# Swin block pair on one core: GpSimd subtracts the mean itself, the negation on VectorE goes, and the norm statistics stand in rings of four

## The chip, the cores and the metric

The kernel runs on one core of one Trainium2 chip. The metric is the device time of one execution in microseconds (us), the median of several runs. The five engines are named as in the profile: PE (TensorE, with its weight loads PEld), DVE (VectorE), ACT (ScalarE), POOL (GpSimd) and SP (the DMA queue's engine).

## The reference

The input is 32 images of 192 channels and 32 x 32 pixels. Two Swin blocks follow one another. Each block normalises every token over its 192 channels, rolls the image, runs window attention (windows of 8 x 8 tokens, 12 heads of 16), projects, adds the residual, normalises again, and runs an MLP with 768 hidden values, GELU and a second residual. What the change touches is the normalisation:

```python
def _layernorm(x, g, b, eps=1e-05):
    mu = x.mean(-1, keepdims=True)
    var = ((x - mu) ** 2).mean(-1, keepdims=True)
    return (x - mu) * jax.lax.rsqrt(var + eps) * g + b

xn = _layernorm(x, norm1_g, norm1_b)
...
x = shortcut + jnp.roll(xs, shift=(SS, SS), axis=(1, 2))
h = _layernorm(x, norm2_g, norm2_b)
h = jax.nn.gelu(h @ fc1_w + fc1_b, approximate=False)
x = x + (h @ fc2_w + fc2_b)
```

The first block rolls inside a mask and has a relative position bias; the second has neither.

## The kernel before, in words

**Tiles.** A tile is 128 tokens, two windows, on 128 partitions. An image has 8 tiles and each passes through two blocks, so there are 32 x 8 x 2 = 512 steps. They are ordered in 128 groups of four (`group_order`), which alternate between the first block of one image and the second block of an earlier one.

**Software pipeline.** Every engine runs the same outer loop, `run(slot)`, with slots s = -6 ... 525, and in slot s it works on several steps at once: statistics of norm1 for step s + 6, its aggregation and normalisation for s + 5, the query and key product for s + 3, scores and softmax for s, the value-weighted sum for s - 2, projection, residual and norm2 for s - 3. The MLP runs per group of four steps, 8 slots behind. `place` = 0 to 3 is the slot's position in it: in place 0 TensorE computes the hidden tiles 0 to 3 (L581), in place 1 the tiles 4 and 5 and, at its end, the first of four output products (L594); places 1 to 3 hold the others. The order within a slot is written out by hand on each engine and is the order of its queue; engines meet through semaphores alone (`ge(name, n)` waits until `name` has counted step n). Every matrix operand is kept as a 16-bit high part and a 16-bit remainder.

**Hidden tiles.** For each of the 6 hidden tiles of a group ScalarE computes GELU (L719), GpSimd copies it to 16 bits (`hidden_hi`, L1133), VectorE subtracts to get the remainder (`hidden_lo`, L964), and TensorE's output product waits for the remainder of tile 5. GpSimd copies tiles 0 to 3 at the end of place 0's slot, and 4 and 5 in place 1's slot, between the remainders of norm1 (L1126) and norm2 (L1111) and the mask. VectorE subtracts tiles 0 and 1 in place 0, and 2 to 5 in place 1.

**Normalisation, what the change touches.** VectorE's `statistics` (L884) and `mean_variance` (L890) leave mean and variance of a step's tokens in `mv`, one slot for norm1 (`which` = 0) and one for norm2 (`which` = 1), in a ring of two steps. `centre` (L903, L904) serves norm1 of step m = s + 5 and norm2 of step m - 8 = s - 3 together: it writes the negated means into `nmean` and variance plus epsilon into `vare`. GpSimd's `scale` (L1070) raises `vare` to the power -0.5 into `rstd`. `normalise` (L1077) then computes (x + nmean) * rstd three times a step: twice in `apply1` (once to 16 bits, once in full) and once in `apply2`. So `nmean`, `vare` and `rstd` are what GpSimd reads, and `mv` is read by VectorE alone; the waits that keep the ring safe (`hi1`, `ln1`, `ln2`) stand in `centre`. `mean_variance` waits only for the statistics. In the VectorE slot the norm1 aggregation comes first, ahead of the reciprocal of the softmax sums (L937), `o_norm` (L944) and the row maximum (L926); the norm2 aggregation comes after `v_lo` (L920), and `centre` after it, ahead of `p_lo` (L931), `qk_lo` (L910) and the residuals (L951). In the GpSimd slot `scale`, `apply1` and `apply2` come last but for place 0's four hidden copies.

TensorE's waits that the prediction speaks of: the first hidden product of place 0 waits for the exponential (ACT L705); `shift_scores` (L527) waits for the row maximum; the output product (L594) waits for the remainder of hidden tile 5.

Of the kernel before, what the change touches and what calls it, by code (L numbers as in the profile page):

```python
# [37 lines left out]
F32 = mybir.dt.float32  # L38
F16 = mybir.dt.float16
BF16 = mybir.dt.bfloat16  # L40
ALU = mybir.AluOpType
# [26 lines left out]
SLABS = SIDE // WS  # L68
QK = 3
AHEAD = 8  # L70
LATE = 8
# [69 lines left out]
def swin_program(nc, x, layers, rel_bias, ident_in, q_mask_in, k_mask_in, out):  # L141
    H2 = C // 2
    with ExitStack() as ctx:
# [50 lines left out]
        bn6 = sb("bn6", [128, 2, 2, 6], F32)  # L194
        mv = sb("mv", [128, 2, 2, 2], F32)
        nmean = sb("nmean", [128, 2, 2], F32)
        vare = sb("vare", [128, 2, 2], F32)
        rstd = sb("rstd", [128, 2, 2], F32)
        half = sb("half", [128, 1], F32)
# [585 lines left out]
        def _(dve):  # L785
# [85 lines left out]
            def slot(s):  # L871
# [14 lines left out]
                def mean_variance(n, which):  # L886
                    a = "12"[which]
                    ge(f"bn{a}a", n)
                    dve.nop(nofuse=True)
                    v.bn_aggr(mv[:, n % 2, which, :], bn6[:, which, n % 2, :]).then_inc(S["bn" + a], 1)  # L890

                def centre(m):

                    r = m % 2
                    if live(m):
                        ge("bn1", m)
                    if live(m - 8):
                        ge("bn2", m - 8)
                    ge("hi1", m - 2)
                    ge("ln1", m - 2)  # L900
                    ge("ln2", m - 10)
                    dve.nop(nofuse=True)
                    v.tensor_scalar(nmean[:, r, :], mv[:, r, :, 0], -1.0, None, ALU.mult)  # L903
                    v.tensor_scalar(vare[:, r, :], mv[:, r, :, 1], EPS, None, ALU.add).then_inc(S["centred"], 1)  # L904
# [107 lines left out]
        def _(pool):  # L1012
# [39 lines left out]
            def slot(s):  # L1052
# [13 lines left out]
                def scale(m):  # L1066

                    ge("centred", m)
                    pool.nop(nofuse=True)
                    g_.tensor_tensor(rstd[:, m % 2, :], vare[:, m % 2, :], half[:, :].broadcast_to([128, 2]), ALU.pow)\  # L1070
                        .then_inc(S["rstd"], 1)

                def normalise(n, which, dst, done):

                    r = n % 2
                    m = dst.shape[-1]
                    g_.tensor_scalar(dst, stream(n, which)[:, 0:m], nmean[:, r, which:which + 1],  # L1077
                                     rstd[:, r, which:which + 1], ALU.add, ALU.mult).then_inc(S[done], 1)

# [139 lines left out]
```

## Time and profile before

| | |
|---|---|
| runs | 4229.83, 4226.32, 4231.19 us |
| median | 4229.83 us |
| the profiled execution | span 4229.7 us, the only time that its page gives |
| granted TensorE clock, mean over the span | 0.999 of full speed |
| steps, groups | 512, 128 |
| DMA, mean over the span | 100 GB/s |

The page gives the busy share of each engine, the waits name what an engine waited for and for how long in total, the list of groups gives for each line the busy time, the mean time of one instruction and the idle time just ahead of it, and the timeline gives instructions with their start in us from the span's start. Instructions of one engine may overlap in these records: the next can start before the last one's end. A line's count such as x512 is over the whole span.

### The profile page before, as it was taken

How to read it: one execution, taken by the hardware profiler on the slowest of the kernel's cores; microseconds unless marked ns; L12 is line 12 of the kernel's file. 1: busy time of each engine (PE TensorE's matmuls, PEld its weight loads, DVE VectorE, ACT ScalarE, POOL GpSimd, SP SyncE). 2: the span in 40 equal slices, each digit the busy share in tenths (PEclk: the TensorE clock that was granted, in tenths of full speed). 3: DMA queues.
4: the chain of work that ended last, by engine and by line, in shares of the span. 5: the costliest groups of instructions: out<-in, count | busy, mean ns of one | idle time of the engine just before them, and what ended most of it. 6: DMA issues, size and time to landing. Idle time of an engine off the chain costs nothing. (4 is left out here: it accounts for less than half of the span.)

```text
span 4229.7 us, 174430 instructions
## 1 busy us (share of the span) xinstructions
PE 3910.8 (92%) x65872; PEld 2873.4 (68%) x65872; DVE 3431.5 (81%) x9093; ACT 2718.6 (64%) x5921; POOL 3089.0 (73%) x6257
## 2 busy tenths in 40 slices
PE   3999999999999999999999999999999999999998
PEld 2667667766766776676676677667667766666765
DVE  6888888888888888888888888888888888888885
ACT  1666666666666666666666666666666666666665
POOL 4777777777777777777777777777777777777774
PEclk9999999999999999999999999999999999999999
DMA  4644545545554454555546455455544545554543
GB/s 101 109 92 103 102 98 100 103 101 97 104 101 97 103 103 98 102 100 103 97 102 103 98 100 105 100 99 103 104 94 104 101 98 101 100 105 95 95 98 62
DMA packets 1545149, 421.03 MB, mean 100 GB/s; under 512 B 1441782, under 2 KB 1542522, under 8 KB 1544316
## 3 DMA queue, kind: packets, MB, share of 16 engines
q1 hardware_dynamic: 1540732, 409.87, 49.6%
q8 instruction: 528, 8.65, 0.9%
q14 instruction: 305, 2.50, 0.2%
q10 hardware_dynamic: 3584, 0.01, 0.0%
HBM read 32.15 MB, written 25.17 MB: 14 GB/s over the span
## 5 line engine op out<-in xcount | busy, mean ns | idle before, releaser
L964 DVE TENSOR_TENSOR hid<-scaled,hid 128x512 f16<-128x512 f32 x768 | 677.7, 895 | 348.2 <-POOL hid L1133 328.1
L594 PE MATMUL bank<-w_fc,hid 128*128 128x192 f16 x9216 | 846.1, 246 | 106.1 <-DVE hid L964 104.7
L581 PE MATMUL ps_s<-xh,w_fc 128*128 128x512 f16 x3840 | 866.6, 379 | 70.6 <-ACT stage L705 67.8
L1070 POOL TENSOR_TENSOR rstd<-vare,half 128x2 f32<-128x2 f32 x520 | 361.3, 695 | 766.8 <-DVE vare L904 766.7
L594 PEld LDWEIGHTS bank<-w_fc,hid 128*128 128x128 f16 x9216 | 761.9, 98 | 195.0 <-DVE v_blk L920 169.6
L581 PEld LDWEIGHTS ps_s<-xh,w_fc 128*128 128x128 f16 x3840 | 355.8, 97 | 567.3 <-issue 109.6
L1133 POOL TENSOR_SCALAR hid<-scaled 128x512 f16<-128x512 f32 x768 | 562.9, 738 | 130.6 <-ACT scaled L719 129.2
L719 ACT ACTIVATE scaled<-ps_s,b_fc 128x512 f32<-128x512 f32 x768 | 529.5, 690 | 155.2 <-PE ps_s L581 121.0
L684 ACT ACTIVATE xs<-xn 128x192 f16<-128x192 f32 x512 | 184.8, 361 | 664.3 <-POOL xn L1077 664.3
L711 ACT ACTIVATE pt<-ps_t 128x768 f16<-128x768 f32 x512 | 415.3, 811 | 304.4 <-PE ps_t L538 301.4
L457 PE MATMUL bank<-w_qkv,xh 128*128 128x384 f16 x2560 | 501.8, 326 | 6.2 <-DMA xh<-xs 3.6
L705 ACT ACTIVATE stage<-ps_s 128x768 f32<-128x768 f32 x512 | 416.1, 813 | 133.6 <-PE ps_s L527 133.6
L926 DVE TENSOR_REDUCE smax<-ps_s 128x12 bf16<-128x768 f32 x512 | 488.1, 953 | 16.3 <-PE ps_s L518 1.4
L931 DVE TENSOR_TENSOR pt<-ps_t,pt 128x768 f16<-128x768 f32 x512 | 489.5, 956 | 12.2
L691 ACT ACTIVATE qk<-bank 128x384 f16<-128x384 f32 x1024 | 449.8, 500 | 10.7 <-PE bank L457 10.5
L700 ACT ACTIVATE v_blk<-bank 64x192 f16<-64x192 f32 x1024 | 332.7, 325 | 138.5 <-PE bank L490 132.3
L538 PE MATMUL ps_t<-ident,stage 128*128 128x128 f32 x3072 | 420.1, 273 | 1.6 <-issue 1.4
L555 PEld LDWEIGHTS bank<-v_blk,pt 128*64 128x64 f16 x18432 | 333.5, 113 | 129.1 <-issue 96.1
L910 DVE SCALAR_TENSOR_TENSOR qk<-bank,qk 128x192 f16<-128x192 f32 x1024 | 315.5, 349 | 104.4 <-ACT qk L691 102.2
L555 PE MATMUL bank<-v_blk,pt 128*64 128x34 f16 x18432 | 384.0, 185 | 5.0 <-DVE pt L931 4.7
L457 PEld LDWEIGHTS bank<-w_qkv,xh 128*128 128x128 f16 x2560 | 245.1, 97 | 180.7 <-DVE x_tok L951 7.0
L920 DVE SCALAR_TENSOR_TENSOR v_blk<-bank,v_blk 64x192 f16<-64x192 f32 x1024 | 357.5, 349 | 7.1
(113 smaller groups left out, 7192.9 us busy)
## 6 DMA issues: line engine op xcount, KB each, us to landing
x_img<-in_x_dram SPq DMA_DIRECT2D x256, 96.0 KB, 2.2
out_dram<-y_img SPq DMA_DIRECT2D x256, 96.0 KB, 2.0
xh<-xs SPq DMA_TRANSPOSE x520, 2.5
qkt<-qk SPq DMA_TRANSPOSE x512, 3.3
ot<-os SPq DMA_TRANSPOSE x512, 2.3
stage<-in_L_conv_fc_w_dram SPq DMA_DIRECT2D x2, 384.0 KB, 4.3
stage<-in_L_conv_w_fc_dram SPq DMA_DIRECT2D x2, 384.0 KB, 4.2
stage<-in_L_conv_qkv_w_dram SPq DMA_DIRECT2D x2, 288.0 KB
```

Of the source, the lines that this page charges most:

```text
L457: last = mm(dst, blocks[:, blk, :], w[:, part, n0:n1], start=(i == 0), stop=(i == 4 and bias is None))
L538: last = nc.tensor.transpose(ps_t[:, g // 3, (g % 3) * TOK:(g % 3 + 1) * TOK], p_tok[:, n % 2, g].rearrange("p a k -> p (a k)"), ident[:, :])
L555: last = mm(ps_o[rows, g * 2 * VW:(g + 1) * 2 * VW].rearrange("p (a d) -> p a d", a=2), pt[:, n % 2, ps, g, rows], v_blk[:, n % 2, vs, :, ...
L581: last = mm(ps_s[:, u % 2, :].rearrange("p (a t) -> p a t", a=GROUP), w_fc1[layer][:, part, m * 128:(m + 1) * 128], xh[:, p % 2 * GROUP:(p ...
L594: mm(bank[:, 0:C], hid16[:, hs, m, tok], w_fc2[layer][:, ws, m, :], start=(m == 0 and i == 0), stop=False)
L691: last = copy(qk[:, n % QK, i * HEADS:(i + 1) * HEADS, places, :], src.broadcast_to([128, HEADS, 2, HD]), ACT.Copy, scale=UNSCALE)
L705: nc.scalar.activation(p_tok[:, n % 2].rearrange("p g a k -> p a g k"), ps_s[:, :, 0:PAIRS * WIN].rearrange("p a (g k) -> p a g k", g=PAIR ...
L719: nc.scalar.activation(hid[:, u % 4, :], ps_s[:, u % 2, :], ACT.Gelu, bias=b_fc1[layer][:, m:m + 1], scale=UNSCALE).then_inc(S["gelu"], 1)
L926: v.tensor_reduce(smax[:, n % 2], ps_s[:, :, 0:PAIRS * WIN].rearrange("p a (g k) -> p a g k", g=PAIRS), AX.X, ALU.max).then_inc(S["max_don ...
L931: v.tensor_tensor(pt[:, n % 2, 1].rearrange("p (b g) t -> p b (g t)", b=2), ps_t[:, :, 0:3 * TOK], pt[:, n % 2, 0].rearrange("p (b g) t -> ...
L964: v.tensor_tensor(hid16[:, 1, m, :], hid[:, u % 4, :], hid16[:, 0, m, :], ALU.subtract)\
L1133: g_.tensor_scalar(hid16[:, 0, m, :], hid[:, u % 4, :], 1.0, 0.0, ALU.mult, ALU.add)\
```

## The change

The mean is no longer negated. `normalise` reads it from `mv` and subtracts it; `nmean` is gone. Since GpSimd now reads `mv`, the ring of `mv` is what its reads have to leave before it is written again: `mv`, `vare` and `rstd` become rings of four steps (`NORMS`), `mean_variance` gets waits for the normalisations of four steps earlier (two more waits for norm1, one more for norm2), and the waits in `centre` go from two steps back to four.

```diff
--- before.py
+++ after.py
@@ -67,6 +67,7 @@
 REGIONS = 4
 SLABS = SIDE // WS
 QK = 3
+NORMS = 4
 AHEAD = 8
 LATE = 8
 
@@ -192,10 +193,9 @@
             .rearrange("p (a g k) -> p a g k", a=2, g=PAIRS)
         x_tok = sb("x_tok", [128, 3 * TILES, C], F32)
         bn6 = sb("bn6", [128, 2, 2, 6], F32)
-        mv = sb("mv", [128, 2, 2, 2], F32)
-        nmean = sb("nmean", [128, 2, 2], F32)
-        vare = sb("vare", [128, 2, 2], F32)
-        rstd = sb("rstd", [128, 2, 2], F32)
+        mv = sb("mv", [128, NORMS, 2, 2], F32)
+        vare = sb("vare", [128, NORMS, 2], F32)
+        rstd = sb("rstd", [128, NORMS, 2], F32)
         half = sb("half", [128, 1], F32)
         spare = sb("spare", [1, 2], F32)
         xn = sb("xn", [128, 2, 2, C], F32)
@@ -886,21 +886,23 @@
                 def mean_variance(n, which):
                     a = "12"[which]
                     ge(f"bn{a}a", n)
+                    ge("ln" + a, n - NORMS)
+                    if which == 0:
+                        ge("hi1", n - NORMS)
                     dve.nop(nofuse=True)
-                    v.bn_aggr(mv[:, n % 2, which, :], bn6[:, which, n % 2, :]).then_inc(S["bn" + a], 1)
+                    v.bn_aggr(mv[:, n % NORMS, which, :], bn6[:, which, n % 2, :]).then_inc(S["bn" + a], 1)
 
                 def centre(m):
 
-                    r = m % 2
+                    r = m % NORMS
                     if live(m):
                         ge("bn1", m)
                     if live(m - 8):
                         ge("bn2", m - 8)
-                    ge("hi1", m - 2)
-                    ge("ln1", m - 2)
-                    ge("ln2", m - 10)
+                    ge("hi1", m - NORMS)
+                    ge("ln1", m - NORMS)
+                    ge("ln2", m - NORMS - 8)
                     dve.nop(nofuse=True)
-                    v.tensor_scalar(nmean[:, r, :], mv[:, r, :, 0], -1.0, None, ALU.mult)
                     v.tensor_scalar(vare[:, r, :], mv[:, r, :, 1], EPS, None, ALU.add).then_inc(S["centred"], 1)
 
                 def qk_lo(n):
@@ -1067,15 +1069,15 @@
 
                     ge("centred", m)
                     pool.nop(nofuse=True)
-                    g_.tensor_tensor(rstd[:, m % 2, :], vare[:, m % 2, :], half[:, :].broadcast_to([128, 2]), ALU.pow)\
+                    g_.tensor_tensor(rstd[:, m % NORMS, :], vare[:, m % NORMS, :], half[:, :].broadcast_to([128, 2]), ALU.pow)\
                         .then_inc(S["rstd"], 1)
 
                 def normalise(n, which, dst, done):
 
-                    r = n % 2
+                    r = n % NORMS
                     m = dst.shape[-1]
-                    g_.tensor_scalar(dst, stream(n, which)[:, 0:m], nmean[:, r, which:which + 1],
-                                     rstd[:, r, which:which + 1], ALU.add, ALU.mult).then_inc(S[done], 1)
+                    g_.tensor_scalar(dst, stream(n, which)[:, 0:m], mv[:, r, which, 0:1],
+                                     rstd[:, r, which:which + 1], ALU.subtract, ALU.mult).then_inc(S[done], 1)
 
                 def apply2(n):
```

## Rows read from the trace of the kernel before

**Rows 1.** busy time, share of the span and instructions of each engine

```profile
PE 3910.8 (92%) x65872; PEld 2873.4 (68%) x65872; DVE 3431.5 (81%) x9093; ACT 2718.6 (64%) x5921; POOL 3089.0 (73%) x6257
```

**Rows 2.** waits of TensorE: engine, line, waited for, us, times, longest

```profile
PE bank L594 <- DVE hid L964: 104.7, 128, 2.6
PE ps_s L581 <- ACT stage L705: 67.8, 124, 0.6
PE ps_s L527 <- DVE smax L926: 62.3, 129, 1.1
```

**Rows 3.** timeline of ScalarE, then TensorE, places 0 and 1

```profile
2002.48 0.80 ACT L705 ACTIVATE stage<-ps_s 128x768 f32<-128x768 f32 x1
...
2008.08 0.69 ACT L719 ACTIVATE scaled<-ps_s,b_fc 128x512 f32<-128x512 f32 x1 [0.53 <-PE ps_s L581]
...
2013.76 0.50 PE L527 MATMUL ps_s<-smax,neg_ident 128*128 128x384 bf16 x2 [0.70 <-DVE smax L926]
...
2015.86 1.65 PE L594 MATMUL bank<-w_fc,hid 128*128 128x192 f16 x18 [0.79 <-DVE hid L964]
```

**Rows 4.** timeline of VectorE, places 0 and 1

```profile
2003.09 0.17 DVE L903 TENSOR_SCALAR nmean<-mv 128x2 f32<-128x2 f32 x1
2003.16 0.16 DVE L904 TENSOR_SCALAR vare<-mv 128x2 f32<-128x2 f32 x1
...
2006.57 0.69 DVE L964 TENSOR_TENSOR hid<-scaled,hid 128x512 f16<-128x512 f32 x1 [2.25 <-POOL hid L1133]
...
2009.05 1.98 DVE L964 TENSOR_TENSOR hid<-scaled,hid 128x512 f16<-128x512 f32 x2
...
2011.61 0.95 DVE L964 TENSOR_TENSOR hid<-scaled,hid 128x512 f16<-128x512 f32 x1 [0.30 <-POOL hid L1133]
...
2012.76 0.94 DVE L926 TENSOR_REDUCE smax<-ps_s 128x12 bf16<-128x768 f32 x1
...
2015.02 0.69 DVE L964 TENSOR_TENSOR hid<-scaled,hid 128x512 f16<-128x512 f32 x1
```

**Rows 5.** timeline of GpSimd, places 0 and 1

```profile
2003.47 0.69 POOL L1070 TENSOR_TENSOR rstd<-vare,half 128x2 f32<-128x2 f32 x1 [1.11 <-DVE vare L904]
...
2006.89 1.43 POOL L1133 TENSOR_SCALAR hid<-scaled 128x512 f16<-128x512 f32 x2 [0.43 <-ACT scaled L719]
2008.92 0.62 POOL L1133 TENSOR_SCALAR hid<-scaled 128x512 f16<-128x512 f32 x1 [0.60 <-ACT scaled L719]
2009.50 0.98 POOL L1126 TENSOR_TENSOR xs<-xn,xs 128x191 f16<-128x191 f32 x1
2010.45 1.06 POOL L1133 TENSOR_SCALAR hid<-scaled 128x512 f16<-128x512 f32 x1
```

**Rows 6.** groups of VectorE: busy us, mean ns, idle before

```profile
L890 DVE BATCH_NORM_AGGREGATE mv<-bn 128x2 f32<-128x6 f32 x1024 | 183.6, 179 | 53.4 <-DVE bn L884 1.8
...
L903 DVE TENSOR_SCALAR nmean<-mv 128x2 f32<-128x2 f32 x520 | 88.3, 170 | 38.8 <-issue 2.0 <-POOL xn L1077 0.6
```

**Rows 7.** durations in ns, min/median/max: L964 (VectorE), L1126 (GpSimd)

```profile
L964 DVE TENSOR_TENSOR hid<-scaled,hid x768: 673/957/1148, 147.1 to 4215.0; 128x512 f16<-128x512 f32 x192
...
L1126 POOL TENSOR_TENSOR xs<-xn,xs x512: 547/554/986, 83.2 to 4144.5; 128x191 f16<-128x191 f32 x171
```

**Rows 8.** the chain that ended last, in order of time: start, us

```profile
4200.88 0.16 DVE nmean L903
```

**Rows 9.** timeline of VectorE, place 2

```profile
2022.09 0.36 DVE L951 SCALAR_TENSOR_TENSOR x_tok<-bank,x_tok 128x192 f32<-128x192 f32 x1 [0.56 <-PE bank L596]
2022.37 0.17 DVE L903 TENSOR_SCALAR nmean<-mv 128x2 f32<-128x2 f32 x1
```

**Rows 10.** group of GpSimd, the norm2 normalisation of the second block

```profile
L1077 POOL TENSOR_SCALAR xn<-x_tok,nmean,rstd 128x192 f32<-128x192 f32 (+1 forms) x512 | 256.6, 511 | 1.9 <-POOL rstd L1070 1.9
```

## The prediction

> **What bounds the kernel now.** I read the busy shares first. TensorE is busy for 92% of the span, VectorE 81%, GpSimd 73% [rows 1], so TensorE's 318.9 us of idleness (4229.7 - 3910.8) is the most that a change on another engine can give back. The waits of TensorE name its owners: 104.7 us for VectorE's last hidden remainder (C below), 67.8 us for ScalarE's exponential (A), 62.3 us for VectorE's row maximum (B), 124 to 129 times each [rows 2]. That is 234.8 us, once per group of four steps (there are 128); nearly all the rest lies before the first MLP. So a step costs 4229.7 / 512 = 8.3 us because TensorE works through it, and the change has to shorten A, B or C.
>
> Then I followed one group in the timeline, from the step in which the hidden products start (place 0) into the next (place 1). The hidden tiles 0 to 5 are each copied by GpSimd (L1133) and then subtracted by VectorE (L964).
> - A ends with the exponential, 2002.48 + 0.80 us [rows 3]. It is followed by VectorE's negation at 2003.09 [rows 4], so the negation of this step comes too late to matter to it.
> - B and C end with the row maximum (2012.76 + 0.94) and with the remainder of tile 5 (2015.02 + 0.69) [rows 4]; TensorE resumes at 2013.76 and 2015.86 [rows 3]. Both stand on a line of VectorE work that starts at 2011.61, and ahead of it VectorE sat idle for 0.30 us, waiting for GpSimd's copy of tile 4 [rows 4].
> - That copy ended at 2010.45 + 1.06 = 2011.51, at the end of a GpSimd line that starts with the copy of tile 3 at 2008.92, after 0.60 us of idleness that ScalarE's GELU ended [rows 5]; and the GELU itself had waited 0.53 us for TensorE [rows 3].
>
> So the path is TensorE, GELU, GpSimd (tile 3, norm1 remainder, tile 4), VectorE, TensorE. The mean, the variance and the normalisation have no place on it.
>
> **The change, part by part.**
>
> **1. The negation goes.** 520 instructions of 170 ns make 88.3 us of busy time [rows 6]. But the next instruction starts 0.07 us after it (2003.09 and 2003.16), while the negation still runs [rows 4]: they overlap, so what is freed is 0.07 to 0.08 us a step, 520 x 0.075 = 39 us of VectorE, and the variance reaches GpSimd 0.075 us earlier. I take 0.075 us, from the starts, since it is what the next instruction sees.
> The Trainium skill (VectorE: DVE Perf Modes, section "The DRAIN you can't avoid") says that the next VectorE operation does not start before the pipe of the last has emptied, though another section of the page excepts operations that are not held; by the plain rule the freed time would be 88 us. The two starts 0.07 us apart speak against it here.
>
> What of the 0.075 us lies on a path? In place 0 GpSimd waited 1.11 us for the variance [rows 5], and then has in one line the power, three normalisations and the copy of tile 0, whose end VectorE awaits for 2.25 us [rows 4]. So tile 0's remainder moves up by 0.075 us, and the remainders behind it by at most that. There it ends: the copy of tile 3 starts when its GELU is there. What the earlier VectorE could still do is to leave GpSimd alone sooner. The two engines slow each other in this stretch: the remainder takes 673 ns at least and 957 at the median, the norm1 remainder on GpSimd 554 at the median and 986 at most [rows 7]. Here tile 3's copy ends at 9.54 (in us from 2000), and then remainder 2, norm1 remainder, remainder 3 and copy 4 end one after another up to 11.51: four turns in 1.97 us, 0.49 each, an alternation. Remainder 2 is issued at 9.05, when copy 3 is already under way (8.92) [rows 4, 5]. Moved up by 0.075 it comes at 8.98, still behind 8.92, so the turns stay the same. Even with 0.13 us, where remainder 2 would go first, the turns are remainder 2, copy 3, norm1 remainder, remainder 3, copy 4, and copy 4 ends within about 0.05 us of where it does. So the gain in B and C is zero; the cover is the GELU's lateness. If that cover went, the gain would be 0.075 us a group.
>
> In the steps of the other places TensorE waits for none of this, and VectorE's earlier start ends in its next wait for a product or a tile. Outside the steady part the normalisation is on the path: in some eight steps of the start, 8 x 0.075 = 0.6 us, and once in the chain that ended last, where the negation stands with 0.16 us [rows 8], worth 0.075 to 0.16. Together 0.7 us.
>
> **2. Three added waits a step on VectorE** (two ahead of the first aggregation, one ahead of the second). What they wait for, normalisations four steps back, was done some 4 x 8.3 us earlier, so none blocks. Their own price: ahead of an aggregation with its one wait and its empty instruction VectorE is idle 53.4 us over 1024, 52 ns each, and ahead of the negation with up to five waits 38.8 over 520, 75 ns [rows 6], which is (75 - 52) / 4 = 6 ns a wait. And where the aggregation lies further back, the negation starts at 2022.37, 0.08 us before the residual in front of it ends (2022.09 + 0.36), with the same five waits passed [rows 9]: a satisfied wait can cost nothing. The bounds are 0 and 52 ns, so 0 to 156 ns a step; I take 6 ns, nearest to what five waits show. Behind the waiting aggregation stand the reciprocal of the sums and, in place 1, remainder 4. That one is idle for 0.30 us waiting for copy 4 [rows 4], so even 2 x 52 ns are covered; without the cover it would be 0.1 us x 128 = 13 us. The wait ahead of the second aggregation comes after remainder 5 (2015.02), which has ended C. On the path: zero.
>
> **3. Subtract for add on GpSimd**, three normalisations a step of 511 ns [rows 10], 0.5 us each in place 0. The operand is one number per partition as before. The trace has no two-step instruction that subtracts a column, so I bound it: below 0 (nothing excludes a gain, but it would be covered like part 1), above by the power, the slowest thing GpSimd does here, 0.69 us for two elements [rows 5], so 0.18 us more each, 0.55 us in place 0. Copy 3 has 0.60 us of idleness in front of it, and 0.43 us stand ahead of copy 1 in the same line, 1.03 us together [rows 5], so the upper bound too is covered in this trace. I take zero, since the two operations are alike in operands and length.
>
> **4. Rings of four.** The wait ahead of the variance is for two steps earlier in the old kernel and four in the new; of the idle time ahead of the negation the old ones account for 0.6 us, once [rows 6], so nothing is gained. No DMA and no entry of any queue is moved.
>
> Sum: 0 in the steady part, -0.7 us at the ends. The profiled execution spans 4229.7 us; the median of the runs, 4229.83, lies 0.1 above it, so both give **4229.1 us**.
>
> **The rivals.**
> - **The gain carries through (faster).** If each group's GpSimd line really begins at the variance, 0.075 us are gained per group: 128 x 0.075 = 9.6 us, 4220. For it: VectorE's 2.25 us of waiting for the line behind the variance. Against it: copy 3's 0.60 us. If VectorE were the bound in every step it would be 39 us, 4191; 81% busy speaks against that. Chance 0.16, of which the second has 0.02.
>  By the DRAIN rule of the Trainium skill the same carrying would give 128 x 0.17 = 22 us, 4208; as the starts contradict it, I give that case 0.01 of these 0.16.
> - **The subtracting normalisation is slow (slower).** Its place is place 0, between the power and copy 0. It decides from 1.03 / 3 = 0.34 us more for each, 0.85 instead of 0.51: then copy 3 starts late and B and C with it. At double the length, 3 x 0.51 = 1.53 us, 0.50 us pass the cover: 128 x 0.50 = 64 us, 4294. For it: GpSimd's times differ widely with the operation (0.69 us for two elements). Against it: the rows of its other forms lie at 0.55 us and below for this size when undisturbed. Chance 0.06.
> - **The added waits are dear and uncovered (slower).** 13 us, as above, 4243. Against it: the 0.30 us. Chance 0.05.
> - That the change does nothing at all to VectorE's load can be left out: the instruction is gone from the text.
>
> **How the numbers follow.** A difference of 0.2%, 8.5 us, is about what a measurement of this kernel can tell from none. No change: 0.73, and it is the forecast, 4229. Faster by over 0.2%: 0.16. Slower by over 0.2%: 0.11. The forecast's own range is about 4224 to 4232 (the three runs spread over 4226.3 to 4231.2, and a few hundredths of a microsecond a group may move in the turns). The wider range takes in the carried gain, down to 4219, and half of the price of dear waits, up to 4237; the slow rivals, 0.11, and the full bound by VectorE are left out.
>
> **What would show it.** Right: VectorE's busy time falls by about 88 us in the list of groups and the variance's idle time stays near 40; GpSimd's wait for the variance stays within some 40 us of 767, with the normalisations still at 0.51 to 0.52 us; TensorE's three waits stay within 5 us of 105, 68 and 62. Wrong: if waits B and C shrink by 5 us each or more, the GpSimd line was bound by the variance; if the normalisations lengthen by over 0.34 us, or idle time of over 0.1 us stands ahead of each aggregation, a slow rival holds.

## The result and the profile after

The changed kernel takes **4530.73 us** (median; 4528.15 to 4532.54), the kernel before 4230.51 beside it: a ratio of 1.0709, with a 95% interval of 1.0694 to 1.0724. That is 300 us slower, and outside the forecast's range. The profiled execution took 4532.54 us with a span of 4530.7. Of all runs below, one execution, of the last experiment, fell into a slow state of the chip (4381.34 us, with a low granted clock in the last two of the 40 slices of its span); its time is left out, but it is the one that was profiled, and its waits are used.

Busy time of each engine, of the changed kernel (against [rows 1]):

```profile
PE 3940.1 (87%) x65872; PEld 2894.4 (64%) x65872; DVE 3390.0 (75%) x8573; ACT 2728.0 (60%) x5921; POOL 3967.5 (88%) x6257
```

GpSimd went from 73% to 88% with the same 6257 instructions, and is now busier than TensorE. VectorE fell by 41 us, and that bought nothing; 23 of the 41 are not the negation but its hidden remainders, which got shorter (L966, 654.4 us in all, against 677.7 in the kernel before). The cause stands in the list of GpSimd's groups (busy us, mean ns | idle before, released by):

```profile
L1135 POOL TENSOR_SCALAR hid<-scaled 128x512 f16<-128x512 f32 x768 | 643.3, 855 | 8.8 <-ACT scaled L719 8.5
L1079 POOL TENSOR_SCALAR xn<-x_tok,mv,rstd 128x192 f32<-128x192 f32 (+1 forms) x512 | 520.7, 1026 | 1.9 <-POOL rstd L1072 1.9
...
L1079 POOL TENSOR_SCALAR xs<-x_new,mv,rstd 128x191 f16<-128x191 f32 x256 | 266.8, 1042 | 53.1 <-POOL rstd L1072 53.1
```

The normalisation takes 1026 to 1042 ns where it took 511 [rows 10] for the first of them. The change swapped one operation in it, add for subtract.

The waits of TensorE, against [rows 2]:

```profile
PE ps_s L527 <- DVE smax L928: 198.0, 129, 2.0
PE ps_s L581 <- ACT stage L705: 174.1, 126, 1.8
PE bank L594 <- DVE hid L966: 102.3, 125, 2.6
PE bank L457 <- DMA ot<-os: 26.1, 34, 2.0
```

Wait B (L527, the row maximum) grew from 62.3 to 198.0 us, wait A (L581, the exponential) from 67.8 to 174.1, and a new one for the attention output's DMA came with 26.1 (before it was 1.8); wait C (L594) is as it was. Together 135.7 + 106.3 + 24.3 - 2.4 = 264 us of the 301 in span. Another 29 us are TensorE's own busy time (3940.1 against 3910.8). The clock has most of that: its mean over the span is 0.994 of full speed instead of 0.999, which makes some 23 us (an estimate: 0.006 x 4530.7 - 0.001 x 4229.7). In the stretches below (span, then PE, PEld, DVE, ACT, POOL busy with their counts, the granted clock, DMA share and GB/s) it falls behind two waits of TensorE, of 1.58 us for the row maximum (it ends at 1226.83) and of 0.79 us for the remainder of tile 5; the output product that follows takes 2.88 us, where it took 1.65 [rows 3].

```profile
1228.00:1232.00 4.00, 3.21 (x22) 2.98 (x22) 2.50 (x7) 1.05 (x3) 3.36 (x6) 0.64 0.63 147
1232.00:1236.00 4.00, 4.00 (x105) 3.38 (x104) 3.07 (x9) 1.71 (x5) 3.37 (x7) 0.93 0.13 29
```

```profile
1228.93 2.88 PE L594 MATMUL bank<-w_fc,hid 128*128 128x192 f16 x18 [0.79 <-DVE hid L966]
```

How GpSimd's lateness reaches TensorE is read from one group's timeline. GpSimd first, from the power in place 0 to the copy of hidden tile 4 in place 1 (start, us; answers to [rows 5]):

```profile
2009.77 0.71 POOL L1072 TENSOR_TENSOR rstd<-vare,half 128x2 f32<-128x2 f32 x1 [0.37 <-DVE vare L906]
2010.69 1.04 POOL L1079 TENSOR_SCALAR xs<-x_new,mv,rstd 128x191 f16<-128x191 f32 x1 [0.21 <-POOL rstd L1072]
...
2013.72 3.35 POOL L1135 TENSOR_SCALAR hid<-scaled 128x512 f16<-128x512 f32 x4
...
2017.99 1.05 POOL L1135 TENSOR_SCALAR hid<-scaled 128x512 f16<-128x512 f32 x1
```

Before, the copy of tile 1 waited 0.43 us and that of tile 3 0.60 us for their GELU [rows 5]. Now all four copies run back to back at 2013.72, with no idle time ahead of any. VectorE's first remainder waits 3.83 us for them where it waited 2.25 [rows 4]:

```profile
2014.44 1.02 DVE L966 TENSOR_TENSOR hid<-scaled,hid 128x512 f16<-128x512 f32 x1 [3.83 <-POOL hid L1135]
```

ScalarE is the second way. Its queue has the 16-bit copy of the norm2 tile (L684) at the head of the slot, and that waits 3.37 us for the third normalisation, where it waited 1.86 (first line, of the kernel before); the values' copy, the transposed copy and the exponential stand behind it:

```profile
2000.21 0.36 ACT L684 ACTIVATE xs<-xn 128x192 f16<-128x192 f32 x1 [1.86 <-POOL xn L1077]
```

```profile
2007.25 0.36 ACT L684 ACTIVATE xs<-xn 128x192 f16<-128x192 f32 x1 [3.37 <-POOL xn L1079]
...
2007.73 0.65 ACT L700 ACTIVATE v_blk<-bank 64x192 f16<-64x192 f32 x2
2008.41 0.81 ACT L711 ACTIVATE pt<-ps_t 128x768 f16<-128x768 f32 x1
2009.12 0.81 ACT L705 ACTIVATE stage<-ps_s 128x768 f32<-128x768 f32 x1
```

TensorE's first hidden product then waits 1.66 us for that exponential, and in place 1 it waits 1.60 us for the row maximum, where it waited 0.70 [rows 3]:

```profile
2010.07 6.77 PE L581 MATMUL ps_s<-xh,w_fc 128*128 128x512 f16 x30 [1.66 <-ACT stage L705]
...
2021.30 0.50 PE L527 MATMUL ps_s<-smax,neg_ident 128*128 128x384 bf16 x2 [1.60 <-DVE smax L928]
```

### The profile page after: what moved, and what is told of

Read it like the earlier page. It is cut to its first block and busy times, and to the rows that moved or that the text cites. A ratio compares the mean times of both kernels' runs of the same rounds, so it can differ in the third digit from the quotient of the medians.

```text
span 4530.7 us, 174414 instructions
## 1 busy us (share of the span) xinstructions
PE 3940.1 (87%) x65872; PEld 2894.4 (64%) x65872; DVE 3390.0 (75%) x8573; ACT 2728.0 (60%) x5921; POOL 3967.5 (88%) x6257
## 5 line engine op out<-in xcount | busy, mean ns | idle before, releaser
L966 DVE TENSOR_TENSOR hid<-scaled,hid 128x512 f16<-128x512 f32 x768 | 654.4, 865 | 568.6 <-POOL hid L1135 563.8
L581 PE MATMUL ps_s<-xh,w_fc 128*128 128x512 f16 x3840 | 866.6, 379 | 176.2 <-ACT stage L705 174.1
L594 PE MATMUL bank<-w_fc,hid 128*128 128x192 f16 x9216 | 864.3, 249 | 103.9 <-DVE hid L966 102.3
L684 ACT ACTIVATE xs<-xn 128x192 f16<-128x192 f32 x512 | 184.7, 361 | 1272.9 <-POOL xn L1079 1272.9
L594 PEld LDWEIGHTS bank<-w_fc,hid 128*128 128x128 f16 x9216 | 776.5, 99 | 196.6 <-DVE v_blk L922 167.2
L581 PEld LDWEIGHTS ps_s<-xh,w_fc 128*128 128x128 f16 x3840 | 355.6, 97 | 673.2 <-issue 218.9
L1072 POOL TENSOR_TENSOR rstd<-vare,half 128x2 f32<-128x2 f32 x520 | 370.9, 713 | 356.8 <-DVE vare L906 356.7
L1135 POOL TENSOR_SCALAR hid<-scaled 128x512 f16<-128x512 f32 x768 | 643.3, 855 | 8.8 <-ACT scaled L719 8.5
L1079 POOL TENSOR_SCALAR xn<-x_tok,mv,rstd 128x192 f32<-128x192 f32 (+1 forms) x512 | 520.7, 1026 | 1.9 <-POOL rstd L1072 1.9
L922 DVE SCALAR_TENSOR_TENSOR v_blk<-bank,v_blk 64x192 f16<-64x192 f32 x1024 | 361.6, 353 | 118.0 <-ACT v_blk L700 110.6
L527 PE MATMUL ps_s<-smax,neg_ident 128*128 128x384 bf16 x1024 | 253.1, 329 | 198.1 <-DVE smax L928 198.0
```

Of the source, the lines that this page charges most:

```text
L581: last = mm(ps_s[:, u % 2, :].rearrange("p (a t) -> p a t", a=GROUP), w_fc1[layer][:, part, m * 128:(m + 1) * 128], xh[:, p % 2 * GROUP:(p ...
L594: mm(bank[:, 0:C], hid16[:, hs, m, tok], w_fc2[layer][:, ws, m, :], start=(m == 0 and i == 0), stop=False)
L966: v.tensor_tensor(hid16[:, 1, m, :], hid[:, u % 4, :], hid16[:, 0, m, :], ALU.subtract)\
L1079: g_.tensor_scalar(dst, stream(n, which)[:, 0:m], mv[:, r, which, 0:1], rstd[:, r, which:which + 1], ALU.subtract, ALU.mult).then_inc(S[do ...
L1135: g_.tensor_scalar(hid16[:, 0, m, :], hid[:, u % 4, :], 1.0, 0.0, ALU.mult, ALU.add)\
```

## The experiments

Times of a single run are named as such; the others are medians beside runs of the kernel before on the same chip. Line numbers differ by a few between the kernels.

### 1. The operation alone, turned back

```diff
-                                     rstd[:, r, which:which + 1], ALU.subtract, ALU.mult).then_inc(S[done], 1)
+                                     rstd[:, r, which:which + 1], ALU.add, ALU.mult).then_inc(S[done], 1)
```

> The changed kernel, with add in place of subtract as the first operation of the normalisation; the mean is still read from mv (the kernel computes (x + mean) * rstd, so the centring has the wrong sign). Theory PAIR (the operation pair subtract, multiply is what takes 1.03 us on GpSimd): the normalisations go back to 0.51 to 0.52 us and the time to 4226 to 4232 us, since the negation, the rings and the waits are worth 0 to 1 us on the path. Theory OPERAND (a column of mv is dearer to read than a column of nmean): the normalisations stay at 1.03 us and the time at 4531. Theory WAITS (rings and added waits cost): normalisations at 0.52 us, time well above 4240.

Measured: **4227.56 us** (10 runs) against 4231.77 (19 runs), ratio 0.9989 (0.9980 to 0.9999). The normalisation, from the list of GpSimd's groups, and TensorE's waits:

```profile
L1079 POOL TENSOR_SCALAR xn<-x_tok,mv,rstd 128x192 f32<-128x192 f32 (+1 forms) x512 | 255.1, 508 | 1.9 <-POOL rstd L1072 1.9
```

```profile
PE bank L594 <- DVE hid L966: 104.7, 128, 2.6
PE ps_s L527 <- DVE smax L928: 62.2, 130, 1.1
PE ps_s L581 <- ACT stage L705: 58.8, 107, 0.6
```

All 300 us are gone with one operation, with the mean still read from `mv`, the rings and waits in place and the negation away. Theory PAIR holds, OPERAND and WAITS fall. In its times, though not in its result (the mean has the wrong sign), this run also is the change as it was meant, and shows what negation, rings and waits are worth together: 4 us, 0.1%, at the edge of what can be told. (Wait A is not shorter for it: behind the 58.8 us the same product waits 11.1 us for the DMA of the tokens, 69.9 together against 67.8.)

### 2. The operation alone, put into the kernel before

```diff
-                    v.tensor_scalar(nmean[:, r, :], mv[:, r, :, 0], -1.0, None, ALU.mult)
+                    v.tensor_scalar(nmean[:, r, :], mv[:, r, :, 0], 1.0, None, ALU.mult)
...
-                                     rstd[:, r, which:which + 1], ALU.add, ALU.mult).then_inc(S[done], 1)
+                                     rstd[:, r, which:which + 1], ALU.subtract, ALU.mult).then_inc(S[done], 1)
```

> The kernel before, with the factor -1 of the negation made +1 and GpSimd subtracting nmean: rings of two, no added waits, nmean as the operand, and the result is the reference's. Theory PAIR: normalisations at 1.02 to 1.04 us and the time 4525 to 4540 us, as in the changed kernel. Theory OPERAND: 0.52 us and 4230. Theory WAITS: 0.52 us or at least under 4300.

Measured: **4543.72 us** (single run), with the normalisation at the long duration and `nmean` as its operand:

```profile
L1077 POOL TENSOR_SCALAR xn<-x_tok,nmean,rstd 128x192 f32<-128x192 f32 (+1 forms) x512 | 519.2, 1023 | 1.9 <-POOL rstd L1070 1.9
```

That is 4 us above the expected range, and 13 above the changed kernel. So the pair of operations is sufficient as well as necessary.

### 3. Which pairs are dear

A first table stood in GpSimd's prologue.

```diff
+            link(g_.memset(xn[:, :, :, :].rearrange("p a b c -> p (a b c)"), 1.0))
+            for _ in range(2): link(g_.tensor_scalar(xn[:, 0, 0, 0:192], xn[:, 0, 1, 0:192], xn[:, 1, 0, 0:1], xn[:, 1, 1, 0:1], ALU.add, ALU.mult))
+            for _ in range(2): link(g_.tensor_scalar(xn[:, 0, 0, 0:192], xn[:, 0, 1, 0:192], xn[:, 1, 0, 0:1], xn[:, 1, 1, 0:1], ALU.subtract, ALU.mult))
...
```

> The kernel before, with 22 more instructions on GpSimd in the prologue, eleven forms of the two-operation instruction, each twice, on 192 or 64 elements of a scratch tile, each waited for by the next. Theory PAIR: add, multiply 0.50 to 0.53 us for 192 elements; subtract, multiply 1.01 to 1.05; if the cost is in the subtraction as such, every form that subtracts is near 1.03 (multiply, subtract; subtract, add) and those without are near 0.52 (multiply, add; add, add; max, multiply); if only a few pairs have a quick program, then max, multiply or add, add are near 1.03 too. The extra is per element if 64 elements cost 0.17 us more and not 0.5. Numbers in the instruction instead of columns: 0.35 for add, multiply. Theory OPERAND: subtract, multiply at 0.52. The whole kernel: longer by 10 to 25 us through the prologue.

It was of little use: VectorE was folding weights at the same time, and one and the same form took 591 and 692 ns, or 1175 and 1672. The kernel as a whole took 4230.41 us (single run), so the prologue hid 22 instructions, against what was expected. The same table at the end, after the last residual, when VectorE is idle, with 13 forms:

```diff
+            pool.wait_ge(S["resid2"], TOTAL)
...
+            for _ in range(3): link(g_.tensor_scalar(xn[:, 0, 0, 0:192], xn[:, 0, 1, 0:192], xn[:, 1, 0, 0:1], xn[:, 1, 1, 0:1], ALU.add, ALU.mult))
...
```

> The kernel before, with a table of two-operation instructions on GpSimd at the end, after the last residual, when VectorE is idle: each form three times, each instruction waited for by the next; the table in the prologue ran beside VectorE's work and mixed its effects in. Theory PAIR, first form (a subtraction is dear): add, multiply 0.50 to 0.53 us for 192 elements, multiply, add the same, multiply, multiply and add, add and max, multiply too; every form with a subtraction 1.0 to 1.06. Second form (only few pairs have a quick program): add, add, multiply, multiply or max, multiply are also at 1.0 or more. In both, the extra is per element: for 64 elements subtract, multiply takes 0.15 to 0.2 us more than add, multiply. The whole kernel: some 25 to 40 us longer, all at its end.

The lines are, in order: with columns as operands and 192 elements add, multiply; subtract, multiply; multiply, add; multiply, subtract; subtract, add; add, add; multiply, multiply; max, multiply; then 64 elements of add, multiply; subtract, multiply; multiply, add; then 192 elements with numbers in the instruction, add, multiply and subtract, multiply (min/median/max in ns):

```profile
L1168 POOL TENSOR_SCALAR xn<-xn x3: 500/501/501, 4222.8 to 4224.0; 128x192 f32<-128x192 f32 x3
L1169 POOL TENSOR_SCALAR xn<-xn x3: 1005/1011/1015, 4224.6 to 4226.8; 128x192 f32<-128x192 f32 x3
L1170 POOL TENSOR_SCALAR xn<-xn x3: 501/501/502, 4227.9 to 4229.1; 128x192 f32<-128x192 f32 x3
L1171 POOL TENSOR_SCALAR xn<-xn x3: 1006/1006/1015, 4229.7 to 4231.9; 128x192 f32<-128x192 f32 x3
L1172 POOL TENSOR_SCALAR xn<-xn x3: 1006/1006/1016, 4233.0 to 4235.2; 128x192 f32<-128x192 f32 x3
L1173 POOL TENSOR_SCALAR xn<-xn x3: 1004/1005/1009, 4236.3 to 4238.5; 128x192 f32<-128x192 f32 x3
L1174 POOL TENSOR_SCALAR xn<-xn x3: 501/501/503, 4239.7 to 4240.9; 128x192 f32<-128x192 f32 x3
L1175 POOL TENSOR_SCALAR xn<-xn x3: 1001/1001/1022, 4241.5 to 4243.7; 128x192 f32<-128x192 f32 x3
L1176 POOL TENSOR_SCALAR xn<-xn x3: 392/392/393, 4244.8 to 4245.8; 128x64 f32<-128x64 f32 x3
L1177 POOL TENSOR_SCALAR xn<-xn x3: 579/579/584, 4246.2 to 4247.6; 128x64 f32<-128x64 f32 x3
L1178 POOL TENSOR_SCALAR xn<-xn x3: 393/394/395, 4248.3 to 4249.3; 128x64 f32<-128x64 f32 x3
L1179 POOL TENSOR_SCALAR xn<-xn x3: 350/350/350, 4249.8 to 4250.6; 128x192 f32<-128x192 f32 x3
L1180 POOL TENSOR_SCALAR xn<-xn x3: 855/856/857, 4251.1 to 4252.9; 128x192 f32<-128x192 f32 x3
```

It is the second form of the theory. Three pairs take 501 ns: add, multiply; multiply, add; multiply, multiply. The five others that were tried take 1001 to 1011, those without a subtraction too (add, add and max, multiply). So it isn't the subtraction that is slow: the pair is outside a small set of quick ones. The price is nearly all per element: 187 ns more for 64 elements (579 against 392) and 510 for 192, which is (510 - 187) / 128 = 2.5 ns an element. Columns as operands cost 150 ns over numbers in the instruction (501 against 350), and the step from quick to slow is the same there, 506 ns (856 against 350). The whole kernel came to 4256.05 us (single run).

### 4. What the slow pair costs by dose

One subtraction (norm2 only, as in the edit shown), and two (norm1 only, `which == 0`), in the kernel before; the mean then has the wrong sign in these normalisations. The last row of the table is the run of part 2.

```diff
-                                     rstd[:, r, which:which + 1], ALU.add, ALU.mult).then_inc(S[done], 1)
+                                     rstd[:, r, which:which + 1], ALU.subtract if which == 1 else ALU.add, ALU.mult).then_inc(S[done], 1)
```

> The kernel before, with subtract in place of add in one of the three normalisations of a step, the one of norm2 (its centring has the wrong sign); nothing else is changed, so GpSimd gets 0.51 us more a step, 2.05 us a group. Theory COVER OF PLACE 0 (what my forecast reckoned with: only what passes 1.03 us a step in place 0 costs time): 4230 us, no change. Theory WHOLE LINE (GpSimd's queue runs as one line from the variance of place 1 through places 2, 3 and 0, and what can be absorbed is its idle time there, some 5.4 us a group without the wait of place 1, which lies on the loop itself): 4228 to 4240 us. Theory PROPORTION (each added microsecond of GpSimd costs a fixed share, 300 us for 3 x 0.51): 4330 us.

> As the run with one, but subtract in the two normalisations of norm1 and add in that of norm2: 1.02 us more a step, 4.1 us a group. Theory COVER OF PLACE 0: 1.02 is just under 1.03, so 4230 us. Theory WHOLE LINE: 4.1 of some 5.4 us of cover, but not evenly spread over the places: 4235 to 4330 us, and less than two thirds of the 300 us. Theory PROPORTION: 4430 us.

From the waits of each run (us; the times are of single runs, that of the kernel before is a median):

| subtractions a step | time | wait A | wait B | wait C | GpSimd waits for variance | for GELU |
|---|---|---|---|---|---|---|
| none (before) | 4230.57 | 67.8 | 62.3 | 104.7 | 766.7 | 129.2 |
| one | 4261.81 | 73.1 | 84.3 | 104.9 | 623.5 | 58.6 |
| two | 4391.05 | 118.0 | 142.3 | 104.8 | 483.3 | 9.4 |
| three | 4543.72 | 174.1 | 201.0 | 103.9 | 377.8 | 8.6 |

The cover of place 0 falls: by it one and two would have been free, and they cost 31 and 160 us. PROPORTION falls too, since the first costs 31, the second 129 and the third 153. WHOLE LINE is right that the first costs least, but it put both too low (one at 10 us at most, measured 31; two at 100 at most, measured 160). One reason is in the starts: measured from the first hidden product of a group (medians over groups 4 to 123 of the trace), with one subtraction copy 0 starts at 2.95 us instead of 2.42, copy 3 still at 5.49, when its GELU is there, but it ends at 6.29 instead of 6.11. VectorE's remainders 0 and 1 start 0.5 and 0.7 us later and now overlap copies 2 and 3, and copy 4 ends at 8.26 instead of 8.08. The 0.18 us x 128 = 23 us are wait B's growth of 22.

### 5. ScalarE's queue

The changed kernel, in place 0 with the norm2 copy behind the values' copy:

```diff
-                if live(s - 4):
+                if live(s - 4) and place != 0:
                     norm2_hi(s - 4)
...
                 if live(s):
                     v_hi(s)
+                if live(s - 4) and place == 0:
+                    norm2_hi(s - 4)
```

> The changed kernel, with one thing moved on ScalarE: in place 0 the 16-bit copy of the norm2 tile, which waits for GpSimd's slow normalisation at the head of the queue, comes behind the copy of the values and no longer ahead of it. Theory SCALAR QUEUE (wait A grew from 68 to 174 us because the values' copy, the transposed copy and the exponential stand behind that wait): A falls by 0.3 to 0.5 us a group, to 110 to 140 us, and the time to 4475 to 4500 us. Rival LATE MAXIMUM (the exponential is late because VectorE's row maximum is): A stays at 174 and the time at 4531. Rival LINE (GpSimd's queue alone sets the period, A and B only share the slack out): A falls and B grows by the same, 4525 to 4535 us.

Measured: 4514.23 us (single run). TensorE's waits A and B:

```profile
PE ps_s L527 <- DVE smax L930: 220.7, 129, 2.1
PE ps_s L581 <- ACT stage L705: 96.5, 124, 1.1
```

A fell by 78 us, so SCALAR QUEUE is right on what made A grow, and LATE MAXIMUM falls. But the time fell by 17 only; it lies between the ranges of SCALAR QUEUE and LINE, and neither has it. As LINE says, B grew, but by 23 and not by the same. A new wait of TensorE for ScalarE's GELU (L504) has another 25 us, wait C fell by 19, and the largest part is TensorE's own busy time: 35 us more (3974.6 against 3940.1 on the page), at a mean granted clock of 0.984 instead of 0.994. With one execution it can't be told how much of that belongs to the edit. GpSimd had little idle time to give: for the variance it waits 346 us, as in the changed kernel (357), and for the GELU 9.

### 6. The negation and the waits by themselves

The changed kernel with the negation back on VectorE and add on GpSimd:

```diff
+        nmean = sb("nmean", [128, NORMS, 2], F32)
...
+                    v.tensor_scalar(nmean[:, r, :], mv[:, r, :, 0], -1.0, None, ALU.mult)
                     v.tensor_scalar(vare[:, r, :], mv[:, r, :, 1], EPS, None, ALU.add).then_inc(S["centred"], 1)
...
-                    g_.tensor_scalar(dst, stream(n, which)[:, 0:m], mv[:, r, which, 0:1],
-                                     rstd[:, r, which:which + 1], ALU.subtract, ALU.mult).then_inc(S[done], 1)
+                    g_.tensor_scalar(dst, stream(n, which)[:, 0:m], nmean[:, r, which:which + 1],
+                                     rstd[:, r, which:which + 1], ALU.add, ALU.mult).then_inc(S[done], 1)
```

> The changed kernel with the negation put back on VectorE (nmean in a ring of four) and add on GpSimd; the rings of four and the three added waits stay. Theory PAIR: 4228 to 4236 us, within 0.2% of the kernel before, and within 0.2% of the run with add from mv; the difference of the two is the negation alone, 0 to 1 us by the forecast, 9.6 us if the 0.075 us carries through in each group. Theory WAITS: near 4531 less what the operation explains.

Measured: **4243.90 us** (10 runs), ratio 1.0029 (1.0020 to 1.0038): 12 us slower than the kernel before and 16 slower than the first experiment, a miss. TensorE's waits on other engines are those of before; what grew are waits that nothing in the profile releases ("issue"):

```profile
PE ps_s L582 <- ACT stage L706: 66.7, 124, 0.6
PE ps_s L528 <- DVE smax L930: 62.5, 129, 1.1
...
PE bank L595 <- issue: 6.0, 10, 1.5
...
PE ps_t L539 <- issue: 3.7, 3, 2.3
...
PE bank L604 <- issue: 2.9, 2, 1.5
...
PE bank L458 <- issue: 1.5, 2, 1.2
PE ps_s L519 <- issue: 1.3, 2, 0.7
```

They make 15.4 us, against 3.0 in the kernel before. In the timeline one looks like this, 1.39 us between two transposes of one pair:

```profile
2091.91 0.27 PE L604 MATMUL bank<-ident,x_tok 128*96 128x128 f32 x1
2093.57 0.27 PE L604 MATMUL bank<-ident,x_tok 128*96 128x128 f32 x1 [1.39 <-issue]
```

So the 12 us lie in 19 stops of TensorE, and not in what a wait of VectorE costs. The times of the DMA packets in the trace say more: in each of the 19 stops the last packet of the queue below (packets, MB, share of the 16 DMA engines) ended 1.2 to 1.8 us before TensorE went on.

```profile
q8 instruction: 528, 8.65, 0.8%
```

In the stop shown the packet ends at 2092.08. The same holds for all 7 stops of the kernel before and, with 1.3 to 2.2 us, for all 10 of the next run, while of all matmuls behind the first group only a tenth start that long after such an end. So TensorE most likely waited for its own instructions, which come in these packets. Why they were late more often in this kernel was not settled; the run with the same waits and one VectorE instruction fewer (next) has half as much of it (7.7 us).

Negation and variance in one VectorE instruction (`sign` holds -1 for the mean and 1 for the variance; the mean gets the 1e-5 added as well):

```diff
-                    v.tensor_scalar(vare[:, r, :], mv[:, r, :, 1], EPS, None, ALU.add).then_inc(S["centred"], 1)
+                    v.scalar_tensor_tensor(out=vare[:, r], in0=mv[:, r], scalar=EPS, in1=sign[:, :, :], op0=ALU.add, op1=ALU.mult)\
+                        .then_inc(S["centred"], 1)
...
-                    g_.tensor_scalar(dst, stream(n, which)[:, 0:m], mv[:, r, which, 0:1],
-                                     rstd[:, r, which:which + 1], ALU.subtract, ALU.mult).then_inc(S[done], 1)
+                    g_.tensor_scalar(dst, stream(n, which)[:, 0:m], vare[:, r, which, 0:1],
+                                     rstd[:, r, which:which + 1], ALU.add, ALU.mult).then_inc(S[done], 1)
```

> The idea of the change without the dear pair: VectorE makes (mean + eps) * -1 and (variance + eps) * 1 in one instruction on the four statistics with a table of signs, GpSimd adds and multiplies; rings of four and the added waits as in the changed kernel (the mean gets eps = 1e-5 added, which the reference has not). Theory PAIR: normalisations at 0.52 us and 4224 to 4232 us, no measurable difference to the kernel before, since the negation was never on the path. If the 0.075 us carries through after all: 4220. If a 4-element instruction with two operands is dearer than the two it replaces: over 4235.

Measured: **4234.14 us** (10 runs), ratio 1.0005 (0.9995 to 1.0014): no difference to the kernel before that can be told, 2 us above the expected range. The saved instruction shows no worth on the path.

### 7. What does shorten the path

The path of waits B and C as the prediction has it (copy 3, norm1 remainder, copy 4, then VectorE) can be tested in the kernel before by moving one instruction:

```diff
+                if mlp and place == 1:
+                    hidden_hi(4)
                 if live(s + 4):
                     norm1_lo(s + 4)
-                if mlp and place == 1:
-                    hidden_hi(4)
```

> The kernel before, with one thing moved: in place 1 GpSimd copies hidden tile 4 ahead of the norm1 remainder and not behind it. If the path of waits B and C is the line tile 3, norm1 remainder, tile 4 on GpSimd and then VectorE, the copy of tile 4 ends up to one turn (0.49 us) earlier and B and C shrink together by 0.2 to 0.5 us a group: 4165 to 4205 us. If the path is elsewhere (VectorE's own remainders 2 and 3, or the GELU of tile 4): 4225 to 4232 us. If the later norm1 remainder makes a DMA late: over 4235.

Measured: **4187.04 us**, ratio 0.9899 (0.9883 to 0.9916):

```profile
PE bank L594 <- DVE hid L964: 104.7, 128, 2.6
PE ps_s L581 <- ACT stage L705: 63.1, 115, 0.6
PE ps_s L527 <- DVE smax L926: 24.8, 68, 1.1
```

In the medians over the groups copy 4 ends at 7.72 us after the first hidden product, where it ended at 8.08, and the remainder of tile 4 starts at 7.83 instead of 8.19: 0.36 us x 128 = 46 us, and the time fell by 44. B gave 37.5 of it, and TensorE's busy time most of the rest (3899.9 us against 3910.8). C, which was expected to shrink with B, did not: the remainder of tile 5 ends 0.35 us earlier (11.93 against 12.28), but so does the row maximum that TensorE goes on from (9.91 against 10.27), and C shows what lies between the two.

The same with the one-instruction negation of part 6:

> The one-instruction negation with the copy of hidden tile 4 first. The negation is off the path, so as the kernel before with that copy first: 4180 to 4190 us; if the earlier variance now counts because the turns of the two engines have changed: under 4178.

Measured: **4182.85 us**, ratio 0.9885 (0.9870 to 0.9900), as with the move alone within the two intervals. This, or the move alone, beats both kernels.

Last, on top of the move, ScalarE's exponential ahead of the transposed copy in place 0:

```diff
+                if live(s) and place == 0:
+                    exp(s)
                 if live(s - 1):
                     p_hi(s - 1)
...
-                if live(s):
+                if live(s) and place != 0:
                     exp(s)
```

> The kernel before with the copy of hidden tile 4 first, and on ScalarE in place 0 the exponential ahead of the transposed copy: aimed at wait A, which the change turned out to touch. If A is set by the two ScalarE instructions of 0.81 us in that order, A falls from 63 us to under 15, and the time by 20 to 60 us, to 4125 to 4167 us; if the GELU of tile 0, which stays where it is, then holds TensorE instead, the time stays within 10 us of 4187.

Measured: 4212.34 us (median of three), ratio 0.9952 (0.9935 to 0.9969): 25 us slower than the move alone, a miss.

```profile
PE ps_s L581 <- ACT scaled L719: 47.4, 126, 0.4
PE ps_s L581 <- ACT stage L705: 22.4, 125, 0.2
```

Wait A went as intended, from 63.1 to 22.4 us, but 47.4 us of waiting for the GELU came in its place. With the 6.7 us that the run with the move alone waits for the tokens' DMA at this product, the sums are the same (69.8 us each), so these waits do not hold the 25 us. The starts do: measured from the end of `shift_scores` in place 0 (medians over groups 4 to 119), the first hidden product starts 0.37 us earlier (0.99 against 1.37), but the GELU of tile 0 starts 0.33 us later (2.97 against 2.64), and the last hidden product ends 0.27 us later (8.41 against 8.13), 35 us over 128 groups. The exponential waits for `shift_scores`; the transposed copy, which used to begin in that time, now stands between it and the GELU.

## Why the prediction was wrong, point by point

**What bounds the kernel: right.** The path TensorE, GELU, GpSimd, VectorE, TensorE was confirmed by the move in part 7, which touched nothing else: 44 us for one copy moved by one place. It shortened B alone; that C would shrink with it did not hold.

**Part 1, the negation: right.** With add, copy 0 starts 0.08 us earlier in the medians (2.34 against 2.42), remainder 0 0.09 (3.06 against 3.15), and from copy 2 on nothing is left (4.28 in both); waits B and C stayed at 62.2 and 104.7. The forecast of 4229 for a change without the dear pair compares with 4227.56 and 4234.14. VectorE's busy time fell by 27 us in the first experiment, where 39 were reckoned: the hidden remainders took 10 more (688.1 us against 677.7). The starts give 0.07 to 0.09 us for the negation. The Trainium skill (VectorE: DVE Perf Modes, section "The DRAIN you can't avoid") has the next operation start only when the pipe of the last is empty, and excepts one that is not held. The starts agree with the exception, and not with the plain rule, by which the whole 0.17 us would have been freed.

**Part 2, the waits: the price right, 12 us unexplained elsewhere.** Idle time ahead of the aggregation and of the variance, in the first experiment's list of VectorE's groups (busy us, mean ns | idle):

```profile
L893 DVE BATCH_NORM_AGGREGATE mv<-bn 128x2 f32<-128x6 f32 x1024 | 183.6, 179 | 64.5 <-DVE bn L884 1.9
...
L906 DVE TENSOR_SCALAR vare<-mv 128x2 f32<-128x2 f32 x520 | 87.9, 169 | 39.2 <-issue 2.9
```

The aggregation has 64.5 us instead of 53.4 [rows 6]: 11.1 us for 1536 added waits, 7 ns each, against the 6 that were taken. The variance has the 39 us that the negation had. The 12 us of the run with the negation back stand in TensorE's stops with nothing that the list of waits names, and have no term in the sum.

**Part 3, subtract for add: this is the step that failed.** "I take zero, since the two operations are alike in operands and length" took the price from a row with other operations, and the upper bound of 0.18 us more for each, from the power, was no bound. Measured: 0.51 us each, 1.53 a step. The rows of before could have warned: no two-operation instruction of GpSimd in them has a pair other than add, multiply and multiply, add, so they held nothing on the price of any other.

**The slow rival: right in kind, too small.** It named the place and took the double length as its case, at a chance of 0.06; but it gave 64 us, where 300 were measured. It counted as cover what GpSimd waits for in place 0, 1.03 us, and let all of it be used before anything moves. Part 4 of the experiments shows that the first half microsecond already costs 31 us, while VectorE's remainders, later, overlap the next copies. And it looked at place 0 alone, while the 1.53 us come in each of the four places. The balance over the whole span is this: GpSimd's busy time grew by 878.5 us (3967.5 - 3089.0), of which the normalisations have 795 and the hidden copies, which take 855 ns on average instead of 738, 80. It waited 766.7 - 356.7 = 410.0 us less for the variance, 129.2 - 8.5 = 120.7 less for the GELU, and 46.4 less for the attention output (48.5 - 2.1). That absorbs 577 us, and the rest, 301, is the span's growth. More than half of the waiting left for the variance, 188 of 356.7 us, is the one in place 1, and there it was 198 in the kernel before, so it absorbed 10: GpSimd waits there for VectorE's line, which starts from GpSimd's own copy of tile 4, so the lateness itself moves it along.

**The other rivals** fell with the first experiment: the gain carried through (4220), as B and C stayed, and dear waits (4243), as a wait costs 7 ns.

**The range** left out the slow rivals by their chance of 0.11; the price of an operation that no row shows should have weighed more in it.

## What to carry to other kernels

An operation that the trace does not show has no price until it is measured: on GpSimd the same instruction, with the same operands and size, took 501 or 1005 ns by its pair of operations, and a negated operand that allows a quick pair is worth more than the instruction that makes it. When an engine off the path gets slower, its idle time is no sum that can be spent: waits on work that hangs on the engine's own output move along, and what becomes late meets other work before the idle time is used up. Put first in a queue what the bounding engine's chain waits for: one copy moved by one place gave 1%.

## What the runs showed of the hardware that was not expected

- GpSimd's two-operation instruction has quick pairs (add, multiply; multiply, add; multiply, multiply: 501 ns for 192 elements) and others at 1001 to 1011 ns, whether they subtract or not; the difference is some 2.5 ns an element.
- TensorE stands still for up to 2.3 us with nothing that the list of waits names, 15.4 us in one kernel and 3.0 in the kernel before, which differs in its rings and three waits a step of VectorE. Each of these stops behind the first group ends 1.2 to 1.8 us after a packet of the queue q8, of the kind `instruction`.
- Behind TensorE waits of 1.58 and 0.79 us the granted clock of a 4 us stretch was 0.64 of full speed, that is, in part at the lower of its two levels, and an output product took 2.88 us instead of 1.65; a slower engine elsewhere so also costs some of TensorE's clock, by the estimate above some 23 us here.
